# Attention of a language-model tower: the two halves of a tile's transposes change places in every other step

## What was changed

The order of the two halves of a turned tile becomes a function of the step, `halves_of`: in a step that follows one with a piece of keys or values, half 1 is transposed first and half 0 second; `high` and `low` follow in the same order, in every other step nothing changes. The wait for the piece moves with it: it stood ahead of the whole step's transposes and now stands ahead of half 0's. No instruction that computes is added or taken away.

```diff
--- before.py
+++ after.py
@@ -960,6 +960,7 @@
         chunk = lambda c: slice(c * BANK, (c + 1) * BANK)
         makes_keys = lambda step: (step // TB + 1, step % TB // 2 - 1) if step < K - TB and step % TB in (2, 4) else None
         makes_values = lambda step: ((step + 2) // TB, (step + 2) % TB // 2) if TB <= step + 2 < K and (step + 2) % TB in (0, 2) else None
+        halves_of = lambda k: (1, 0) if makes_keys(k + 1) or makes_values(k + 1) else (0, 1)
 
         def closes(step):
 
@@ -1051,8 +1052,14 @@
             def turn(k):
 
                 e.wait_ge(s["normed"], START + k + 1)
-                for half in range(2):
+                for half in halves_of(k):
                     e.wait_ge(s[f"low_ready{half}"], START + k)
+                    if half == 0 and makes_keys(k + 1):
+                        n, c = makes_keys(k + 1)
+                        e.wait_ge(s["keys_ready"], START + 2 * n + c + 1)
+                    if half == 0 and makes_values(k + 1):
+                        n, i = makes_values(k + 1)
+                        e.wait_ge(s["v_full_ready"], START + 2 * n + i + 1)
                     for j in range(4):
                         mm = e.transpose(psT[:, half, j * P:(j + 1) * P], probs[:, k % 4, (4 * half + j) * P:(4 * half + j + 1) * P], ident[:])
                     mm.then_inc(s["turned"], 1)
@@ -1100,12 +1107,6 @@
             for step in range(K + 14):
                 if LAG <= step < K + LAG:
                     gather(step)
-                if step >= 1 and makes_keys(step - 1):
-                    n, c = makes_keys(step - 1)
-                    e.wait_ge(s["keys_ready"], START + 2 * n + c + 1)
-                if step >= 1 and makes_values(step - 1):
-                    n, half = makes_values(step - 1)
-                    e.wait_ge(s["v_full_ready"], START + 2 * n + half + 1)
                 for b, c in adds_out(step - 1):
                     e.wait_ge(s["out_added"], START + 2 * b + c + 1)
                 if 2 <= step <= K + 1:
@@ -1145,8 +1146,8 @@
                 n, i = k // TB, k % TB
                 if i % 4 == 0 and n > 0:
                     e.wait_ge(s[f"spent{i // 4}"], START + n)
-                for half in range(2):
-                    e.wait_ge(s["turned"], START + 2 * k + half + 1)
+                for nth, half in enumerate(halves_of(k)):
+                    e.wait_ge(s["turned"], START + 2 * k + nth + 1)
                     e.copy(probsT[:, 0, 4 * half:4 * half + 4, i * P:(i + 1) * P], psT[:, half, :].rearrange("p (j s) -> p j s", j=4)
                            ).then_inc(s[f"high_ready{half}"], 1)
 
```

## The computation

```python
q = jnp.einsum('bsd,hde->bhse', x, Wq) + bq[None, :, None, :]
k = jnp.einsum('bsd,hde->bhse', x, Wk) + bk[None, :, None, :]
v = jnp.einsum('bsd,hde->bhse', x, Wv) + bv[None, :, None, :]
scores = jnp.einsum('bhqe,bhke->bhqk', q, k) / math.sqrt(D_MODEL)
attn = jax.nn.softmax(scores, axis=-1)
heads = jnp.einsum('bhqk,bhke->bhqe', attn, v)
concat = heads.transpose(0, 2, 1, 3).reshape(heads.shape[0], heads.shape[2], -1)
return concat @ Wo
```

## The kernel as it stood

| | before |
|---|---|
| median of 3 runs | 3126.18 us (3123.29 to 3127.78) |
| the profiled execution | 3125.94 us |
| its span in the trace | 3124.1 us |
| TensorE busy (PE) | 2803.0 us, 90% |
| VectorE busy (DVE) | 2299.1 us, 74% |
| ScalarE busy (ACT) | 1749.2 us, 56% |
| GpSimd busy (POOL) | 2093.1 us, 67% |

### Its profile

How to read it: one execution, slowest core, us unless ns; L and a number is a source line. 1 busy time by engine, 2 the same in 40 slices (tenths; PEclk the granted TensorE clock), 3 DMA queues, 4 the chain that set the end, 5 groups by cost and what they waited for, 6 DMA issues and landing times.

```text
span 3124.1 us, 44631 instructions
## 1 busy us (share of the span) xinstructions
PE 2803.0 (90%) x14652; PEld 2258.4 (72%) x14652; DVE 2299.1 (74%) x4039; ACT 1749.2 (56%) x3398; POOL 2093.1 (67%) x1520
## 2 busy tenths in 40 slices
PE   1569989696999999779999999999999999999997
PEld 0446666595888888557777777777777777777776
DVE  1459989536666666558888888888788887888876
ACT  0279888334665656425555555555555555555553
POOL 5479978104777777427777777777776776777764
PEclk9989999798999999779999999999999999999998
DMA  1011100000000000101011111011101101111100
GB/s 45 22 37 25 28 21 15 28 1 28 1 1 1 1 1 1 50 31 44 32 34 44 34 39 37 34 44 37 38 31 34 42 34 34 38 44 34 44 19 8
DMA packets 44692, 87.01 MB, mean 28 GB/s; under 512 B 10676, under 2 KB 24780, under 8 KB 43824
## 3 DMA queue, kind: packets, MB, share of 16 engines
q1 hardware_dynamic: 42928, 81.00, 8.0%
q0 software_dynamic: 1536, 3.15, 0.4%
HBM read 64.44 MB, written 1.05 MB: 21 GB/s over the span
## 4 chain that ended last, share of the span: by engine, by line
PE 43%; DVE 5%; ACT 4%; issue 3%; POOL 1%; ACTq 0%; POOLq 0%; DVEq 0%
PE lat_ps_h L2138 18%; PE lat_ps_s L2088 9%; PE lat_ps_z L2149 7%; PE lat_ps_t L2117 6%; PE lat_ps_s L2104 2%; ACT lat_zsq L1994 2%; DVE latm_wk L1827 1%; DVE latm_share L1833 1%; ACT latm_wk L2001 1%; ACT latm_share L2008 1%; ACT latm_sc L1968 1%; POOL lat_zz L1758 1%; POOL latm_wq L1721 1%; ACT latm_att L1977 0%; DVE latm_attT L1814 0%
## 5 line engine op out<-in xcount | busy, mean ns | idle before, releaser
L1745 POOL TENSOR_TENSOR latm_att<-latm_sc,latm_tot 128x500 f32<-128x500 f32 (+1 forms) x416 | 421.5, 1013 | 473.1 <-DVE latm_tot L1808 462.5
L2138 PE MATMUL lat_ps_h<-latm_attT,latm_share 125*128 125x512 f32 (+1 forms) x2472 | 679.5, 407 | 10.5 <-DVE latm_attT L1814 8.8
L1987 ACT CAST latm_attT<-lat_ps_t 125x512 fp32r<-125x512 f32 (+1 forms) x512 | 301.6, 589 | 667.7 <-PE lat_ps_t L2117 667.7
L1758 POOL TENSOR_TENSOR lat_zz<-lat_zz,lat_zsq 128x512 f32<-128x512 f32 x508 | 654.8, 1289 | 14.6 <-ACT lat_zsq L1994 7.4
L2138 PEld LDWEIGHTS lat_ps_h<-latm_attT,latm_share 125*128 125x128 f32 (+1 forms) x2472 | 462.4, 189 | 134.2 <-DVE latm_attT L1814 29.6
L2149 PE MATMUL lat_ps_z<-latm_attT,lat_vc 100*128 100x512 f32 x1536 | 483.1, 423 | 0.2 <-ACT lat_zsq L1994 0.2
L995 POOL TENSOR_SCALAR mha_probs<-mha_probs,mha_inv 128x1024 f32<-128x1024 f32 x128 | 364.6, 2849 | 121.8 <-DVE mha_inv L1216 121.7
L1814 DVE TENSOR_TENSOR latm_attT<-lat_ps_t,latm_attT 125x512 fp32r<-125x512 f32 (+1 forms) x512 | 348.8, 681 | 109.4 <-ACT latm_attT L1987 109.1
L2088 PE MATMUL lat_ps_s<-latm_wk,lat_xr 128*128 128x500 f32 (+1 forms) x1248 | 361.6, 399 | 33.8 <-DVE latm_share L1833 19.9
L457 POOL TENSOR_TENSOR ret_probs<-ret_probs,ret_shared 128x1024 f32<-128x1024 f32 x128 | 306.1, 2424 | 49.4 <-ACT ret_probs L590 49.4
L2117 PEld LDWEIGHTS lat_ps_t<-ident,latm_att 128*125 128x125 f32 (+1 forms) x2048 | 283.1, 174 | 64.5 <-POOL latm_att L1745 16.8
(11 more groups left out here) (356 smaller groups left out, 4821.3 us busy)
## 6 DMA issues: line engine op xcount, KB each, us to landing
lat_w_in<-in_w_fives SPq DMA_DIRECT2D x52, 640.0 KB, 4.2
lat_wq_in<-in_wq_fives SPq DMA_DIRECT2D x52, 320.0 KB, 3.0
latm_share<-latm_share SPq DMA_DIRECT2D x200, 50.0 KB
ret_qk_head<-ret_qk_parts SPq DMA_DIRECT2D x256, 32.0 KB, 2.0
moe_w<-in_W SPq DMA_DIRECT2D x2, 1024.0 KB, 4.7
ret_shared<-in_xpos_q SPq DMA_DIRECT2D x1, 1024.0 KB, 5.6
ret_shared<-in_xpos_k SPq DMA_DIRECT2D x1, 1024.0 KB, 5.0
latw_wkv<-in_Wkv SPq DMA_DIRECT2D x1, 1024.0 KB
```

The source lines that it names most:

```text
L1745: nc.gpsimd.tensor_tensor(att[:, k % SLOTS].rearrange("p (j l) -> p j l", j=QH)[:, 0:n, 0:L], sc[:, u, 0:n * L].rearrange("p (j l) -> p j ...
L1758: nc.gpsimd.tensor_tensor(dst, dst, zsq[:, n % 2], ALU.add).then_inc(s["zz_added"], 1)
L1987: e.copy(attT[0:w, n % 2, 0], ps_t[0:w, :]).then_inc(s["attT_high"], 1)
L2138: mm = e.matmul(ps_h[:, f, c, :], share[0:w, q % 2, w_part, cols], attT[0:w, n % 2, a_part], start=(n % NS in (0, QH) and (a_part, w_part) ...
```

## Measured

Run time stayed within half a per cent, down by 0.31%.

| | before | after |
|---|---|---|
| median | 3126.25 us (3120.43 to 3130.45, 14 runs) | 3116.06 us (3111.82 to 3120.68, 14 runs) |
| ratio | | 0.9969, 95% interval 0.996 to 0.9977 |
| profiled execution, span | 3125.94 us, 3124.1 us | 3113.54 us, 3111.7 us |

The kernel is faster by 10.2 us by the medians, 0.3%.

The account below looks back on a forecast made before the run. TensorE, busy 128.63 of 130 us, was taken to set the attention's pace. Gains of 10.1 us (28 settled steps) and 1 (first two), less 0.6 (output transposes), left 10.5; predicted 3115.5 us, range 3112 to 3121.5.

Parts of the forecast that it names:

- The main cause: Second layer's attention: TensorE sets the pace and waits only for finished keys; half 1's four transposes fill that hole.
- The hole: TensorE's wait between gather and transposes behind a keys piece: 0.36 us in each of 28 settled steps, 10.1 us won.
- the first two keys steps: Attention's first two keys steps, before any gather: longer waits, at most 0.54 us won back each, 1 us together.
- The output transposes: Two output transposes behind a swapped turn wait for half 0's later release: 0.3 us lost each, 0.6 together.
- The slack of the next turn: Turn behind a swapped one, needing half 0 freed second: about 1.1 us of slack stays, less 0.36.
- The other side: All 60 swapped steps: wait between halves breaks the transposes' stream, 0.27 us each, 16 us lost, 3132 us; slower given 0.04.
- the thirty steps behind a values piece: Attention's thirty values steps: no wait for values was seen, so they are swapped for nothing.

## Afterwards

### Why the prediction was right, and which of its terms were not

The forecast was 3115.5 us (range 3112 to 3121.5) and the time is 3116.06. In what follows a turn is the eight transposes of a step, a keys step one whose turn comes behind a new piece of keys, a quiet step one with no piece ahead of its turn, and a settled step one with a gather (weights times values) ahead of its turn.

**The main cause holds.** TensorE sets the pace of this attention (128.63 of 130 us busy at a granted clock of 1.00 before, 130.00 after), and before the change it stood still while ScalarE and VectorE took a finished piece of keys out of the bank of half 0. Four transposes into the bank of half 1 now fill that hole: thirty waits of transposes for keys became two, and the stage from the first to the last transpose went from 520.2 to 510.8 us. With half 1 first but the wait for the piece left ahead of both halves the stage was 522.2 us long and the kernel no faster than before (ratio 1.0007, interval 0.9998 to 1.0016); with only the steps behind a piece of values swapped, so that in the keys steps the wait had moved to half 0 but half 0 still went first, it was 522.2 us as well (1.0003, 0.9994 to 1.0012). So it is the filled hole, and neither the order of the banks nor the place of the wait alone. With only the keys steps swapped it was 510.5 us and 3115.94 us, the whole gain. The keys were not quite TensorE's only wait: two of the last turns waited 1.3 us in all for GpSimd's weights, before and after alike.

**The hole was sized well.** It was put at 0.36 us in each of 28 settled keys steps, from 1.73 us between the starts of gather and transposes against 1.37 in a quiet step. That distance is 1.40 us now, 0.33 less; up to the scores behind it the step won 0.38 us (2.58 to 2.20), since the transposes also took less time (0.85 us from their start to the scores before, 0.80 now). Over the 28 steps the mean from gather to scores went from 2.577 to 2.203 us, 10.5 us in all, where 10.1 was forecast. The idle time that the profile books to these waits would have said less than half: 0.17 to 0.18 us a step, 4.9 us over the 28 (8.0 for all thirty, less 1.56 for each of the first two).

The two engines do work on the two banks side by side, as the move needs: the transposes into half 1 begin at 919.14 while VectorE works on half 0 until 919.41. The Trainium skill, page "PSUM — Partial Sum Buffer", section "Summary: rules for kernel authors", says that what is read from PSUM while a matmul runs should lie in another bank than the one that it writes, or at least in another quadrant; by that rule the hole can be filled with half 1, which lies in a bank of its own, and the trace agrees.

**The step that failed: the first two keys steps.** They have no gather ahead of their turn and wait longest, and 1 us for the two was booked as won. Nothing was won. The rows around the first of them, of the kernel before and of the changed one:

```profile
758.97 1.09 PE L1057 MATMUL mha_psT<-ident,mha_probs 128*128 128x128 f32 x8 [1.56 <-DVE mha_keys L1197]
...
761.30 1.03 PE L1057 MATMUL mha_psT<-ident,mha_probs 128*128 128x128 f32 x8
```

```profile
757.29 0.60 PE L1064 MATMUL mha_psT<-ident,mha_probs 128*128 128x128 f32 x4
...
759.11 0.63 PE L1064 MATMUL mha_psT<-ident,mha_probs 128*128 128x128 f32 x4 [1.22 <-DVE mha_keys L1198]
...
760.00 1.28 DVE L1224 TENSOR_TENSOR mha_probsT<-mha_psT,mha_probsT 128x512 fp32r<-128x512 f32 x2
...
761.43 1.07 PE L1064 MATMUL mha_psT<-ident,mha_probs 128*128 128x128 f32 x8 [0.30 <-DVE mha_probsT L1224]
```

Four transposes did go into the hole (in 0.60 us, where 0.54 was estimated), but half 0 is now the second one to be freed (761.28), and with no gather in between the next turn waits 0.30 us for it. From the turn ahead of the hole to the one behind it took 7.30 us before (754.00 to 761.30) and 7.37 after (754.06 to 761.43). The second such step went from 7.00 us (761.30 to 768.30) to 7.15 (761.43 to 768.58). So the two lost 0.2 us together. The prediction weighed the late release of half 0 in the settled steps, where a gather of 1.5 us covers it, and at the output transposes, but not here.

**The output transposes** turn a finished part of the output in the bank of half 0, and two of the four times they follow a swapped turn. They wait for the same late release: scores to output transposes took 1.49 us before (1031.00 to 1032.49) and 1.86 after (1025.31 to 1027.17), and 1.47 against 1.81 the second time, 0.71 us together where 0.6 was forecast.

**The slack of the next turn.** The turn behind a swapped one needs half 0, now freed second by VectorE's subtraction. Between that release and the turn 1.1 us were read off, and 0.36 of them were to be lost, as TensorE comes earlier. But 1.07 us are left (subtraction done at 921.74, next turn at 922.81): the subtraction came earlier too. It ends 2.60 us after the start of its turn in both kernels (922.16 to 924.76 before, 919.14 to 921.74 after).

**The other side** was a loss: the wait between the halves would break the stream of transposes in all sixty swapped steps, for 3132 us. In the settled steps it did not come: eight transposes take 1.05 us behind a keys piece and 1.03 behind a values piece, as in a step without a swap (1.04). Only in the first two keys steps were the halves parted.

**The sum.** 10.5 for the settled steps, less 0.2 for the first two together and 0.7 for the output transposes, makes 9.6 from single steps, and 9.4 as the stage measured; 10.5 was forecast for it. So the settled steps gave 0.4 us more than forecast and the first two 1.2 less. The forecast time stands 0.2 us below what its own sum gives (3126.18 less 10.5 is 3115.7). The 10.2 of the medians is the stage's gain within its interval (0.9960 to 0.9977 of 3126.25 is 12.5 to 7.2 us), so that the forecast came within 0.6 us of the time is in part luck. The five traces have 1846.8 to 1849.9 us behind the last transpose, the two kernels of the traced pair at the ends; the 3 us by which that pair differs there are put down to the spread of untouched code, which is argued and not shown.

### To carry to other kernels

When an engine that sets the pace waits for a shared buffer, look for work in its own queue that is ready and goes elsewhere, and put that ahead of the wait; the gain is at most the smaller of the hole and that work. Read the hole as the distance between two fixed instructions in a step with and without the wait (0.36 us read, 0.33 to 0.38 won), and not as the idle time booked to the wait (0.17). The buffer that is now filled last is also freed last: check its next user in every kind of step, also at the start and the end where the work between is missing (a hole of 1.56 us gave nothing back there). Swap only where there is a wait: the thirty steps behind a values piece took the same order and gave nothing.

### What the runs showed of the hardware beyond that

The place of a wait among the three waits ahead of a turn went with another restart of TensorE. With the wait for the keys ahead of the two others the transposes began 0.05 us after the keys were done (922.11 to 922.16, in the kernel before), between them 0.11 us (927.46 to 927.57, where half 1 also went first), and behind both, directly ahead of the transposes, 0.15 us (929.56 to 929.71, half 0 first as before). Each is the same within 0.01 us in all 28 settled keys steps of its trace. Over thirty steps the last made most of the 2 us by which the attention was longer than before with the values' steps alone swapped. Why the restart differs was not tried.

A transpose's weights are loaded ahead when nothing holds TensorE up: in a quiet step the load starts 0.23 us before its matmul (925.64 and 925.87 in the kernel before), behind the wait for the keys both start at 922.16. With the hole filled the load behind a keys piece starts 0.23 us ahead again (918.91 and 919.14). The Trainium skill, page "TensorE: Matmul & The Clock Gate", section "Step-by-step: what each phase is for", says that TensorE pulls weight loads ahead of matmuls in flight where the row groups do not conflict or the load goes to its background weight buffer. The trace agrees: these loads start while the gather's matmuls still run (1.54 us from 924.49 in the quiet step).
